# One subtraction moved from VectorE to GpSimd, and the router's Exp put ahead of the attention's start signals

## The chip, the cores and the metric

The kernel runs on one core of a Trainium2 chip. The metric is the time of one execution on the device in microseconds (us); the median of three runs stands for the kernel.

## The reference

One transformer block on a single sequence of 2048 tokens with 128 channels, in float32. The input is layer-normalised; the result goes into two branches, and their outputs are added to the input:

```
xn = layernorm(x)                                # 2048 x 128
q, k, v = split(xn @ W_attn.T + b_attn)          # 16 heads of 8 channels
att = softmax(causal(q k^T / sqrt(8)))           # 2048 x 2048 for each head
attention = (att @ v) @ W_proj.T + b_proj
probs = softmax(xn @ choice_w.T)                 # router: 8 experts
G, I = top_k(probs of each expert, 512)          # each expert picks 512 tokens
ffn = scatter_add(I, G * (silu(xn[I] @ w1) @ w2))
out = x + attention + ffn
```

## The kernel before, in words

The tokens lie in 16 tiles of 128 (NT), and in 4 chunks of 512 (NC). The program of each engine is written out by hand in one block, and semaphores alone order the engines against each other. The work has a preparation and then four passes, one for each group of four heads.

**Preparation.** Layer norm, transposes, and the products q, k and v. The score products are to be made in bf16 without loss, so q and k (`qT` and `kT`, 128 x 2048, float32) are each split into three bf16 parts (`parts`): part 0 is the cast of the number, part 1 the cast of what is left, part 2 what is left after that. The columns are cut in two pieces, `PIECES[0]` (512 columns) and `PIECES[1]` (1536 columns). ScalarE makes the casts (`cast(side, i, part)`, L619, the instruction at L626; side 0 is k, side 1 is q, i is the piece). The subtractions (`remainder(side, i, part)`, L772, the instruction at L777) are VectorE's, but for the query side of piece 0, which GpSimd does (L532). Here `remainder(1, 1, 0)` writes qT less its part 0 back to qT, and raises the semaphore `s_rem[1][1]`, for which ScalarE's cast of part 1 waits; `remainder(1, 1, 1)` subtracts that part in turn, writes part 2 and raises `s_cast[1][1]`. Piece 1's instructions have 128 x 1536 elements.

The sync queue stores all parts to DRAM (`store_parts`, L369) in the order part 0 of k, part 0 of q, part 1 of k, and so on, first columns 512 to 1023 of piece 1 and then the rest, and stages them from there into `q_aug` and `k_aug` (L321, L338), chunk by chunk. A bound on the scores is shared between partitions by GpSimd's partition_all_reduce (L535); from it VectorE makes a flag (L805). If the flag is set, TensorE, VectorE and the sync queue run a second way to find the shifts; with this data it isn't, and the engines read it (L824 on VectorE, L1120 on TensorE, L397 on the sync queue) and branch past that code.

**The router.** TensorE multiplies xn with the router's weights (the logits, L1110). VectorE takes the maximum (L811) and subtracts it (L812), ScalarE makes the Exp (L673), VectorE sums (L816), inverts (L817) and multiplies (L818). Then VectorE reads the flag, copies the first group's values (L1007) and enters the first group.

**The groups.** Each group goes through 40 steps (k). In each, TensorE makes the scores of two pairs of heads (L1146), ScalarE exponentiates them (L691), VectorE masks the tiles on the diagonal (L998), and TensorE multiplies with the values (L1163). Beside the steps of the first group VectorE and TensorE search, bit by bit, for each expert's threshold (L890 to L897 and L1171); beside the second the lists of tokens are built, beside the last two the experts run. TensorE's scores wait for `s_exp`, which ScalarE raises once by hand (L670) ahead of the first group, and then with every exponential. ScalarE also raises `s_pfree` by hand (L671).

**Order on the engines around the change.** ScalarE's queue, from L661: casts and roots of piece 1, the table of Exp with a small activation (L667), the casts of part 1 (k, then q), the two increments, the wait for L812, Exp (L673), a wait for the shifts, then the groups. VectorE's queue, from L801: `remainder(0, 1, 0)`, shifts, flag, `remainder(1, 1, 0)`, `remainder(0, 1, 1)`, then L811, L812, `remainder(1, 1, 1)`, L816, L817, L818. GpSimd's queue, from L534: the reduction (L535), the addition of the projection's bias to the residual (L542, 128 x 2048, float32), a wait for all parts to be in DRAM, and the memset and filling of the payload table for the lists (L546 to L560).

Of the kernel before, what the change touches and what calls it, by code (L numbers as in the profile page):

```python
# [10 lines left out]
ALU = mybir.AluOpType  # L11
ACT = mybir.ActivationFunctionType
# [3 lines left out]
def block_kernel(nc, x, w_attn, b_attn, w_proj, b_proj, choice_w, w1, w2, out):  # L16
# [10 lines left out]
    PIECES = [(0, N), (N, T)]  # L27
# [63 lines left out]
    with ctx:  # L91
        def sb(name, shape, dt=F32):
            return ctx.enter_context(nc.sbuf_tensor(name, shape, dt))

        def sem(name):
            return ctx.enter_context(nc.semaphore(name))
# [15 lines left out]
        qT = sb("qT", [P, T])  # L112
        kT = sb("kT", [P, T])
        parts = sb("parts", [P, 2, 3, T], BF16)
# [31 lines left out]
        r_p = sb("r_p", [P, NT, E])  # L146
# [86 lines left out]
        s_lmax = sem("logits_centred")  # L233
        s_lexp = sem("logits_exp")
# [5 lines left out]
        s_shift = sem("shift_ready")  # L240
        SIDES = ("k", "q")
        s_cast = [[sem(f"{x}_part_cast{i}") for i in range(2)] for x in SIDES]
        s_rem = [[sem(f"{x}_remainder{i}") for i in range(2)] for x in SIDES]
# [55 lines left out]
        def flat(i):  # L299
            return bank[i // 2][:, i % 2, :]  # L300
# [183 lines left out]
        def _(pool):  # L484
# [43 lines left out]
            a, b = PIECES[0]  # L528
# [9 lines left out]

            pool.wait_ge(s_bias, 48)
            pool.tensor_tensor(x_sb[:, :, :], x_sb[:, :, :], b_o[:, :].unsqueeze(1).broadcast_to([P, NT, C]), ALU.add)\  # L542
                .then_inc(s_base, 1)
# [64 lines left out]
        @block.scalar  # L608
        def _(act):
            def deviation(c):  # L610
                ns = slice(TPC * c, TPC * (c + 1))
                act.wait_ge(s_var, c + 1)
                act.activation(rstd[:, ns], mv[:, ns, 1], ACT.Sqrt, bias=EPS).then_inc(s_std, 1)

            def copy_xnT(c):
                act.wait_ge(s_xt_ps, c + 1)
                act.activation(xnT[:, c * N:(c + 1) * N], flat(3 * (c % 2) + 2), ACT.Copy).then_inc(s_xt, 1)  # L617

            def cast(side, i, part):  # L619


                a, b = PIECES[i]
                src = (kT, qT)[side]
                if part >= 1:
                    act.wait_ge(s_rem[side][i], part)
                act.activation(parts[:, side, part, a:b], src[:, a:b], ACT.Copy).then_inc(s_cast[side][i], 1)  # L626

            def root(c):
                act.wait_ge(s_mm, c + 1)
                act.activation(bound[:, c * N:(c + 1) * N], bound_sq[:, c * N:(c + 1) * N], ACT.Sqrt)\  # L630
                   .then_inc(s_mb, 1)

            deviation(0)
            deviation(1)
            copy_xnT(0)
            deviation(2)
            deviation(3)
            for c in range(NC):
                if c + 1 < NC:
                    copy_xnT(c + 1)  # L640
                if c == 0:
                    act.wait_ge(s_bias, 48)
                act.wait_ge(s_qkv_ps, c + 1)

                cs = slice(c * N, (c + 1) * N)
                for side, (dst, ready) in enumerate(((kT, s_k), (qT, s_q))):
                    src = flat(3 * (c % 2) + 1 - side)
                    act.activation(sq[:, side, cs], src, ACT.Square, bias=b_qk[:, 1 - side:2 - side])\
                       .then_inc(s_sq, 1)
                    act.activation(dst[:, cs], src, ACT.Identity, bias=b_qk[:, 1 - side:2 - side]).then_inc(ready, 1)  # L650
                if c < 2:
                    if c == 0:
                        act.wait_ge(s_k, 1)
                        act.wait_ge(s_q, 1)
                    for side in range(2):
                        cast(side, 0, c)
                if c >= 2:
                    root(c - 2)
            act.wait_ge(s_k, NC)
            act.wait_ge(s_q, NC)  # L660
            cast(0, 1, 0)  # L661
            root(NC - 2)
            cast(1, 1, 0)
            root(NC - 1)

            act.wait_ge(s_ident, 1)
            act.activation(unread[:, :], ident[:, 0:1], ACT.Exp)  # L667
            for side in range(2):
                cast(side, 1, 1)
            act.sem_inc(s_exp, SB)  # L670
            act.sem_inc(s_pfree, PB)  # L671
            act.wait_ge(s_lmax, 1)
            act.activation(r_p[:, :, :], r_p[:, :, :], ACT.Exp).then_inc(s_lexp, 1)  # L673
            act.wait_ge(s_shift, 2)

            def expert_tanh(x, i):
                if i % TPE in H_TURN:
                    e, f = EPG * x + i // TPE, H_TURN.index(i % TPE)
                    act.wait_ge(s_hread, FH * e + f + 1)
                    act.activation(th[:, f, :], hx[:, f, :], ACT.Tanh, scale=0.5).then_inc(s_th, 1)  # L680

            def group(g, extra=None):
                for u in range(NU):
                    c, j = STEPS[u // 2]
                    off = max(0, j - TPC * c) * P
                    p = u % 2
                    act.wait_ge(s_sready, NU * g + u + 1)
                    if p == 0:

                        act.wait_ge(s_pfree, NS * g + u // 2 + 1)  # L690
                    act.activation(probs[:, (u // 2) % PB, 2 * p:2 * p + 2, off:N],  # L691
                                   scores[u % SB][:, :, off:N], ACT.Exp, scale=SCALE).then_inc(s_exp, 1)
                    if extra and p == 0 and u // 2 - 2 in EXPERT_STEPS:
                        extra(EXPERT_STEPS.index(u // 2 - 2))

            with act.Fori(0, EXPERT_G) as g:
                group(g)
            with act.Fori(0, G - EXPERT_G) as x:

                group(x + EXPERT_G, lambda i: expert_tanh(x, i))  # L700

        @block.vector
        def _(dve):
# [68 lines left out]
            def remainder(side, i, part):  # L772
                a, b = PIECES[i]
                src = (kT, qT)[side]
                dve.wait_ge(s_cast[side][i], part + 1)
                dst, done = ((src, s_rem), (parts[:, side, 2, :], s_cast))[part]
                dve.tensor_tensor(dst[:, a:b], src[:, a:b], parts[:, side, part, a:b], ALU.subtract)\  # L777
                   .then_inc(done[side][i], 1)
# [10 lines left out]
            for c in range(NC):  # L789
# [3 lines left out]
                if c >= 1:  # L793
# [9 lines left out]
            shifts(1, NC)  # L803
            dve.wait_ge(s_fall, 1)
            dve.tensor_scalar(flag[:, :], flag_max[:, 1:2], BOUND_LIMIT ** 2, None, ALU.is_gt).then_inc(s_flag, 1)  # L805
            remainder(1, 1, 0)
            remainder(0, 1, 1)

            dve.wait_ge(s_logit, 1)
            logits = flat(6)[:, 0:NT * E].rearrange("p (n e) -> p n e", e=E)  # L810
            link(dve.reduce_max(g_red[:, :], logits, AX.X))  # L811
            dve.tensor_tensor(r_p[:, :, :], logits, g_red[:, :].unsqueeze(2).broadcast_to([P, NT, E]),  # L812
                              ALU.subtract).then_inc(s_lmax, 1)
            remainder(1, 1, 1)
            dve.wait_ge(s_lexp, 1)
            link(dve.reduce_sum(g_red[:, :], r_p[:, :, :], AX.X))  # L816
            link(dve.reciprocal(g_red[:, :], g_red[:, :]))  # L817
# [498 lines left out]
```

## Time and profile before

| | us |
|---|---|
| median of three runs | 376.79 |
| the three runs | 376.79, 381.35, 376.44 |
| the profiled execution's own time | 376.79 |
| its span, first to last instruction | 374.7 |
| TensorE matmul busy | 326.4 |
| ScalarE busy | 295.5 |
| VectorE busy | 218.5 |
| GpSimd busy | 126.5 |

The profile is of one execution. An engine's busy time is the time in which one of its instructions ran; an engine's sequencer, which reads registers, branches and waits on semaphores, is not in it and is shown as DVEq, POOLq and so on. Rows of the timeline give the start in us from the span's start, the duration in us, engine, line, operation, what is written and read, and the count; in brackets stand the idle time of the engine before it and what ended it. The clock granted to TensorE is given in tenths of 2.4 GHz.

### The profile page before, as it was taken

The page shows a single profiled execution, that of the slowest core. Times are in us where ns is not written, and L with a number is a line of the kernel's source. Part 1 is how long each engine was busy: PE and PEld are TensorE (multiplying, and loading weights), DVE is VectorE, ACT ScalarE, POOL GpSimd, SP SyncE. Part 2 cuts the span into 40 slices and gives each one's busy share as a digit, 9 for nine tenths or more (in the row PEclk, how much of TensorE's full clock was granted, in tenths as well). Part 3 has the DMA queues.
Part 4 walks back from the last instruction along what each step waited for, and adds up shares of the span by engine and source line. Part 5 has one row for each costly group of instructions (what it writes and reads, how often), then busy time and mean ns, then how long its engine had stood idle before and what let it go on. Part 6 is the DMA issues. An engine that isn't in the chain of part 4 may idle for free.

```text
span 374.7 us, 7404 instructions
## 1 busy us (share of the span) xinstructions
PE 326.4 (87%) x2453; PEld 109.5 (29%) x2453; DVE 218.5 (58%) x606; ACT 295.5 (79%) x376; POOL 126.5 (34%) x122
## 2 busy tenths in 40 slices
PE   0774848899999699999998989999999899999972
PEld 0442702122222122222222232424242233232362
DVE  4849987866766888669657353342255432526443
ACT  1297729589899688988997989899979899898800
POOL 8420243800000000038830008584868041606150
PEclk9999559699999999999999999999999999999996
DMA  6044575710110210014422113151436131312057
GB/s 169 0 167 117 159 274 209 210 52 0 52 46 22 71 52 24 29 30 132 117 65 71 53 33 52 53 107 52 83 88 128 42 73 14 49 39 21 7 89 224
DMA packets 33679, 30.69 MB, mean 82 GB/s; under 512 B 3688, under 2 KB 28480, under 8 KB 33648
## 3 DMA queue, kind: packets, MB, share of 16 engines
q1 hardware_dynamic: 27248, 24.00, 19.9%
q0 software_dynamic: 6400, 6.30, 10.4%
q8 instruction: 17, 0.28, 0.3%
q14 instruction: 14, 0.11, 0.1%
HBM read 14.36 MB, written 15.93 MB: 81 GB/s over the span
## 4 chain that ended last, share of the span: by engine, by line
PE 69%; DVE 16%; ACT 5%; issue 4%; DMA 4%; POOL 1%; POOLq 1%; DVEq 0%; SPq 0%; ACTq 0%
PE bank L1163 31%; PE bank L1146 20%; PE bank L1232 5%; PE bank L1224 5%; DVE probs L998 4%; ACT probs L691 3%; PE bank L1196 2%; DVE onehot L941 2%; PE bank L1110 2%; DMA x_sb<-in_L_attn_x_dram 1%; DVE cand L895 1%; DMA xn<-total_dram 1%; DMA total_dram<-m_space,token 1%; PE bank L1171 1%; PE bank L1074 1%
## 5 line engine op out<-in xcount | busy, mean ns | idle before, releaser
L691 ACT ACTIVATE probs<-bank 128x1024 f32<-128x1024 f32 (+3 forms) x320 | 264.0, 934 | 41.2 <-PE bank L1146 39.2
L1163 PE MATMUL bank<-probs,v_grp 128*32 128x512 f32 (+3 forms) x1280 | 153.7, 553 | 12.5 <-DVE probs L998 11.8
L1146 PE MATMUL bank<-q_aug,k_aug 51*128 51x512 bf16 (+3 forms) x640 | 106.8, 358 | 3.2 <-ACT probs L691 2.9
L600 POOL DMA_INDIRECT total_dram<-m_space,token x32 | 50.4, 1575 | 93.7 <-DVE m_space L986 86.4
L998 DVE TENSOR_TENSOR probs<-probs,causal 128x256 f32<-128x256 f32 x128 | 50.6, 425 | 37.8 <-ACT probs L691 37.1
L1146 PEld LDWEIGHTS bank<-q_aug,k_aug 51*128 51x128 bf16 x640 | 27.6, 93 | 149.4 <-ACT probs L691 109.7
L941 DVE TENSOR_SCALAR onehot<-slot_iota,slot 128x512 bf16<-128x512 f16 x128 | 37.0, 357 | 9.7 <-PE bank L1196 9.7
L1163 PEld LDWEIGHTS bank<-probs,v_grp 128*32 128x32 f32 x1280 | 25.4, 108 | 51.2 <-DVE probs L998 19.1
L577 POOL DMA_DIRECT2D w_x<-in_L_ffn_w_dram x8 | 7.5, 943 | 90.7 <-DVE gate L960 90.7
L580 POOL DMA_INDIRECT parts<-xn_dram,token x32 | 31.8, 992 | 9.7 <-issue 9.7
L974 DVE COPY m_space<-bank 128x512 f32<-128x512 f32 x16 | 11.0, 687 | 24.2 <-PE bank L1224 24.2
L1232 PE MATMUL bank<-w_x,hT 128*128 128x128 f32 x128 | 18.5, 288 | 2.6 <-DVE hT L979 2.6
L1014 DVE COPY y_acc<-bank 128x512 f32<-128x512 f32 x16 | 11.1, 691 | 14.2 <-PE bank L1163 14.2
L1224 PE MATMUL bank<-xgT,w_x 128*128 128x512 f32 x32 | 18.0, 645 | 0.0
L1232 PEld LDWEIGHTS bank<-w_x,hT 128*128 128x128 f32 x128 | 15.5, 191 | 6.1 <-issue 3.1
L890 DVE TENSOR_REDUCE passed<-bank 128x8 f32<-128x128 f32 x30 | 8.7, 289 | 14.6 <-PE bank L1171 14.6
L1196 PE MATMUL bank<-onehot,parts 128*32 128x512 bf16 x128 | 12.8, 389 | 1.9 <-DVE onehot L941 1.9
L986 DVE TENSOR_TENSOR m_space<-bank,gate 128x512 f32<-128x512 f32 x8 | 5.5, 690 | 13.4 <-PE bank L1232 13.4
L979 DVE SCALAR_TENSOR_TENSOR hT<-th,m_space 128x512 f32<-128x512 f32 x16 | 11.0, 685 | 4.1 <-ACT th L680 4.1
L680 ACT ACTIVATE th<-m_space 128x512 f32<-128x512 f32 x16 | 10.3, 642 | 0.0
L1074 PE MATMUL bank<-xnT,wT 128*128 128x512 f32 x16 | 9.5, 722 | 0.8 <-ACT xnT L617 0.8
L897 DVE TENSOR_TENSOR above<-r_p,cand 128x128 bf16<-128x128 f32 x30 | 8.9, 296 | 1.0
(128 smaller groups left out, 237.7 us busy)
## 6 DMA issues: line engine op xcount, KB each, us to landing
y_dram<-y_acc SPq DMA_DIRECT2D x16, 256.0 KB, 2.2
q_aug<-product_dram SPq DMA_DIRECT2D x32, 96.0 KB
k_aug<-product_dram SPq DMA_DIRECT2D x32, 96.0 KB, 2.4
w_x<-in_L_ffn_w_dram POOLq DMA_DIRECT2D x16, 128.0 KB, 2.8
product_dram<-parts SPq DMA_DIRECT2D x4, 384.0 KB, 3.2
product_dram<-parts SPq DMA_DIRECT2D x6, 256.0 KB, 3.0
product_dram<-parts SPq DMA_DIRECT2D x2, 768.0 KB, 4.8
x_sb<-in_L_attn_x_dram SPq DMA_DIRECT2D x4, 256.0 KB, 4.7
```

Source lines behind the costliest of these rows:

```text
L580: pool.indirect_dma_start(x_got[:, i, t, :], None, xn_dram, bass.IndirectOffsetOnAxis(ap=token[:, e, t:t + 1], axis=0))\
L600: pool.indirect_dma_start(total_dram, bass.IndirectOffsetOnAxis(ap=token[:, e, t:t + 1], axis=0), y_exp[:, e % 2, t, :], None, compute_op= ...
L691: act.activation(probs[:, (u // 2) % PB, 2 * p:2 * p + 2, off:N], scores[u % SB][:, :, off:N], ACT.Exp, scale=SCALE).then_inc(s_exp, 1)
L941: last = dve.tensor_scalar(onehot[:, i % 2, a, :], slot_iota[:, :], slot[:, n, e:e + 1], None, ALU.is_equal)
L998: dve.tensor_tensor(tile, tile, causal[:, :].unsqueeze(1).broadcast_to([P, 2, P]), ALU.min).then_inc(s_mask, 1)
L1014: dve.tensor_copy(y_acc[:, c % 2, :], acc).then_inc(s_accfree, 1)
L1074: pe.matmul(flat(f + i), wT[:, i, :], xnT[:, c * N:(c + 1) * N], start=True, stop=True)
L1146: last = pe.matmul(scores[u % SB][:, a, off:N], k_aug[HEAD_ROWS[a], p, j * P:(j + 1) * P], q_aug[HEAD_ROWS[a], p, c * N + off:(c + 1) * N] ...
L1163: last = pe.matmul(acc[32 * h:32 * h + 32, off:N], v_grp[:, j, h, :], probs[:, k % PB, h, off:N], start=(k in CHUNK_START), stop=(k in CHU ...
L1196: last = pe.matmul(spare[PK_W * a:PK_W * (a + 1), :], payload[:, n, EPP * s + a, :], onehot[:, i % 2, a, :], start=(n == 0), stop=(n == NT ...
L1224: pe.matmul(spare, w1_x[:, i, f * P:(f + 1) * P], xgT[:, :], start=True, stop=True)\
L1232: last = pe.matmul(spare[:, t * C:(t + 1) * C], hT[:, f, t * P:(t + 1) * P], w2_x[:, i, f, :], start=(f == 0), stop=(f == FH - 1))
```

## The change

Three edits. The first remainder of the query side of piece 1 goes from VectorE to GpSimd, which does it between the reduction (L535) and the addition of the bias (L542). The second remainder of the query side, VectorE's, goes from behind L812 to a place ahead of L811, right behind the key side's. On ScalarE the two increments by hand come after the router's Exp instead of before the wait for L812, and the wait for the shifts is dropped.

```diff
@@ GpSimd, behind L535
+            a, b = PIECES[1]
+            pool.wait_ge(s_cast[1][1], 1)
+            pool.tensor_tensor(qT[:, a:b], qT[:, a:b], parts[:, 1, 0, a:b], ALU.subtract).then_inc(s_rem[1][1], 1)
             pool.wait_ge(s_bias, 48)
             pool.tensor_tensor(x_sb[:, :, :], x_sb[:, :, :], b_o[:, :].unsqueeze(1).broadcast_to([P, NT, C]), ALU.add)\
                 .then_inc(s_base, 1)
@@ ScalarE, L667
             act.activation(unread[:, :], ident[:, 0:1], ACT.Exp)
             for side in range(2):
                 cast(side, 1, 1)
+            act.wait_ge(s_lmax, 1)
+            act.activation(r_p[:, :, :], r_p[:, :, :], ACT.Exp).then_inc(s_lexp, 1)
+
+
             act.sem_inc(s_exp, SB)
             act.sem_inc(s_pfree, PB)
-            act.wait_ge(s_lmax, 1)
-            act.activation(r_p[:, :, :], r_p[:, :, :], ACT.Exp).then_inc(s_lexp, 1)
-            act.wait_ge(s_shift, 2)
@@ VectorE, L803
             shifts(1, NC)
             dve.wait_ge(s_fall, 1)
             dve.tensor_scalar(flag[:, :], flag_max[:, 1:2], BOUND_LIMIT ** 2, None, ALU.is_gt).then_inc(s_flag, 1)
-            remainder(1, 1, 0)
-            remainder(0, 1, 1)
+            for side in range(2):
+                remainder(side, 1, 1)
 
             dve.wait_ge(s_logit, 1)
             logits = flat(6)[:, 0:NT * E].rearrange("p (n e) -> p n e", e=E)
             link(dve.reduce_max(g_red[:, :], logits, AX.X))
             dve.tensor_tensor(r_p[:, :, :], logits, g_red[:, :].unsqueeze(2).broadcast_to([P, NT, E]),
                               ALU.subtract).then_inc(s_lmax, 1)
-            remainder(1, 1, 1)
             dve.wait_ge(s_lexp, 1)
```

## Rows read from the trace of the kernel before

**Rows 1.** The page: span, busy times, and TensorE's clock in 40 slices of 9.37 us.

```profile
span 374.7 us, 7404 instructions
...
PE 326.4 (87%) x2453; PEld 109.5 (29%) x2453; DVE 218.5 (58%) x606; ACT 295.5 (79%) x376; POOL 126.5 (34%) x122
...
PEclk9999559699999999999999999999999999999996
```

**Rows 2.** Timeline of TensorE, 43 to 53 us.

```profile
43.85 1.35 PE L1146 MATMUL bank<-q_aug,k_aug 51*128 51x512 bf16 x6
...
52.56 1.94 PE L1163 MATMUL bank<-probs,v_grp 128*32 128x512 f32 x8 [5.40 <-DVE probs L998]
```

**Rows 3.** Timeline of VectorE, 40 to 52 us.

```profile
40.35 1.74 DVE L777 TENSOR_TENSOR qT<-qT,parts 128x1536 f32<-128x1536 f32 x1
42.02 1.74 DVE L777 TENSOR_TENSOR parts<-kT,parts 128x1536 bf16<-128x1536 f32 x1
43.87 0.29 DVE L811 TENSOR_REDUCE g_red<-bank 128x16 f32<-128x128 f32 x1
44.20 0.29 DVE L812 TENSOR_TENSOR r_p<-bank,g_red 128x128 f32<-128x128 f32 x1
44.40 1.75 DVE L777 TENSOR_TENSOR parts<-qT,parts 128x1536 bf16<-128x1536 f32 x1
46.07 0.28 DVE L816 TENSOR_REDUCE g_red<-r_p 128x16 f32<-128x128 f32 x1
46.38 0.25 DVE L817 RECIPROCAL g_red<-g_red 128x16 f32<-128x16 f32 x1
46.67 4.57 DVE L818 TENSOR_TENSOR r_p<-r_p,g_red 128x128 f32<-128x128 f32 x1
51.32 0.43 DVE L1007 COPY v_grp<-v_all 128x512 f32<-128x512 f32 x1
```

**Rows 4.** The chain of waits, 46 to 53 us: start, length, what.

```profile
48.10 2.81 issue
50.92 0.02 DVEq L859
```

**Rows 5.** Timeline of GpSimd, 20 to 60 us.

```profile
25.47 1.15 POOL L532 TENSOR_TENSOR parts<-qT,parts 128x512 bf16<-128x512 f32 x1 [2.60 <-ACT parts L626]
37.81 2.44 POOL L535 PARTITION_ALL_REDUCE flag_max<-flag_max  x1 [11.18 <-DVE flag_max L801]
46.60 4.49 POOL L542 TENSOR_TENSOR x_sb<-x_sb,b_o 128x2048 f32<-128x2048 f32 x1 [6.35 <-issue]
```

**Rows 6.** Instructions of L542 and L535: durations in ns, first and last start.

```profile
L542 POOLq MODIFY_POOL_CONFIG  x2: 82/82/83, 39.5 to 39.6; - x2
...
L535 POOLq MODIFY_POOL_CONFIG  x2: 7/7/7, 26.6 to 26.6; - x2
```

**Rows 7.** Timeline of ScalarE, 42 to 49 us.

```profile
42.12 1.48 ACT L626 ACTIVATE parts<-qT 128x1536 bf16<-128x1536 f32 x1 [1.27 <-DVE qT L777]
44.52 0.31 ACT L673 ACTIVATE r_p<-r_p 128x128 f32<-128x128 f32 x1 [0.91 <-DVE r_p L812]
44.78 3.83 ACT L691 ACTIVATE probs<-bank 128x1024 f32<-128x1024 f32 x5
```

**Rows 8.** Timeline of the sync queue's issues, 42 to 50 us.

```profile
42.70 4.16 SPq L369 DMA_DIRECT2D product_dram<-parts  x6
48.89 0.81 SPq L321 DMA_DIRECT2D q_aug<-product_dram  x2
```

**Rows 9.** Timeline of all engines, 61 to 67 us.

```profile
61.91 0.17 DVE L895 TENSOR_SCALAR cand<-thr 128x8 int32<-128x8 int32 x1
...
62.37 3.51 POOL L546 MEMSET parts<- 128x4096 bf16 x1 [11.29 <-DMA product_dram<-parts]
...
63.74 2.17 DVE L895 TENSOR_SCALAR cand<-thr 128x8 int32<-128x8 int32 x1
...
66.38 0.23 PE L1171 MATMUL bank<-above,ones_pp 128*128 128x128 bf16 x1 [1.64 <-DVE above L897]
```

## The prediction

> **What bounds the kernel now.** I read the page first, then the chain of waits between 36 and 53 us, then the timelines of VectorE, ScalarE, GpSimd, TensorE and the sync queue around the edited lines. The profiled execution spans 374.7 us; over most of it TensorE (87% busy) and ScalarE (79%) share the bound [rows 1]. The edit lies in the short stretch between the layer's preparation and the first group of attention, which ends when VectorE has masked the first tile (L998) and TensorE can start its value matmuls (L1163). There TensorE sits idle for 5.40 us and starts at 52.56 [rows 2]; it runs at 1.2 GHz in both slices around this place [rows 1]. What ends that wait is VectorE: L1007 begins at 51.32 and is followed at once by the mask [rows 3]. The chain leads from L1007 back through VectorE's sequencer (the load of the flag and the branch of L824 and L825, then 2.81 us in which nothing shows [rows 4]) to L818, issued at 46.67 [rows 3]. From there it goes back over L817 and L816 to the query remainder at 44.40, then L812 and L811 [rows 3]. So the softmax of the router, with one remainder in its middle, sets the start of the attention. From L818's start to L1007's start it is 51.32 - 46.67 = 4.65 us, and whatever delays L818 delays every later stage, as all of them queue behind the first group.
>
> **The change, part by part.** Times are those of the profiled execution.
>
> (1) VectorE loses the query remainder at L777, 1.74 us at 40.35 [rows 3]. GpSimd gets it, behind the reduction of L535 and ahead of L542. The decisive row is GpSimd's idle time: L535 ends at 37.81 + 2.44 = 40.25, and L542, which waits for nothing that was still under way (the biases had long been loaded), starts at 46.60 after 6.35 us put down to "issue" [rows 5]. The queue shows two MODIFY_POOL_CONFIG for L542 at 39.5, and two for L535 at 26.6, right after the last ordinary operation, where 11.18 us of idle time covered them [rows 5, 6]. I read this as a switch of GpSimd's code back from the reduction, which whatever comes next must wait out. The subtract is now next, so it starts at 46.60, not 40.3.
>
> The Trainium skill, page "GPSIMD Engine Reference", section 2.1 "Instruction dispatch", says that the first call after freshly loaded code pays about 6 us that no instruction shows. By that rule the forecast stands, without it the first rival below holds; the trace agrees with 6.35 us.
>
> Its duration: 1.15 us for 512 columns with two inputs, 4.49 us for 2048 [rows 5], so (4.49 - 1.15)/1536 = 2.17 ns a column and 1.15 + 1024 x 2.17 ns = 3.38 us for 1536. Bounds: 3.37 (three quarters of 4.49) and 3.45 (three times 1.15). It ends at 49.98.
>
> (2) ScalarE's second cast of the query side waits for this. It took 1.48 us from 42.12 [rows 7]; now it runs from 50.01 to 51.49. Queued behind it on ScalarE are the router's Exp (L673) and all score exponentials.
>
> (3) VectorE now has the key remainder (earlier than before, and of no use: its store stands behind the query's in the sync queue), then the second query remainder, which waits for that cast, and only then L811. It is ready at 51.51. But GpSimd starts L542 at 49.98 and needs 4.49 us, to 54.47. In the trace of before L818, with both inputs in SBUF, took 4.57 us where its like with the same 128 columns (L812) took 0.29; it began 0.07 us after L542 and ended at 51.24, 0.15 us after it [rows 3, 5]. The remainder too has two inputs in SBUF, so I hold it to 54.47 and add 1.75 - 0.29 + 0.15 = 1.61: it ends at 56.08. Bounds: 53.26 (not held at all) and 56.22 (its full 1.75 after L542).
>
> The Trainium skill, page "SBUF — State Buffer", section "Who interferes with whom", says that such a VectorE operation and a GpSimd operation that reads SBUF exclude each other for a whole instruction, by order of issue. It speaks against this change: by it the remainder waits 2.96 us for L542, where a mere sharing would give the second rival. The trace agrees by L818's 4.57 us, though for 128 columns only.
>
> (4) From there the steps of before, with their spacing [rows 3, 7]. The operation behind a remainder starts 0.08 before its recorded end: L811 at 56.00. L812 follows 0.33 later at 56.33, the Exp 0.32 after that at 56.65, for 0.31 to 56.96. L816 starts at 56.98, L817 0.31 later at 57.29, L818 0.29 later at 57.58. Before, the Exp was hidden beside the 1.75 us remainder; now it lies on the path. L818 is no longer held by L542, but this gives nothing back: the sequencer's way through flag and branch took until 51.3 by itself [rows 4]. With the same 4.65 us L1007 starts at 62.23. That is 62.23 - 51.32 = 10.91 us late. Bounds of the 4.65: 1.84, if the 2.81 us had come from L818's hold; above it no row speaks, and I allow a third of the 2.81 more, 5.6 in all.
>
> (5) ScalarE's increments that open TensorE's score matmuls come after the Exp, at 56.96, instead of before it (scores ran at 43.85 [rows 2]). Three pairs of score matmuls take 1.35 us [rows 2], so 0.45 each; the first exponential starts near 57.4 and the two that the mask needs end near 59.4 (five took 3.83 us [rows 7]). The mask is due after 62.23 + 0.43 us. VectorE's own delay hides this with some 3 us to spare; without that cover it would cost up to the Exp's 0.31 plus the 0.45. Removing the wait for the shifts saves nothing: VectorE had finished them before the logits.
>
> (6) The sync queue sends the second piece's parts in six transfers, the last when the second query remainder is done (46.15 before, 56.08 now: 9.93 late), then stages chunk 1 (48.89 before) [rows 8]. It moves by 9.93 us, its users by 10.91, so no staged transfer becomes late. GpSimd's memset of the payload waits for these transfers: 62.37 + 9.93 = 72.30. In the first group's own time, 10.91 later than before, that is 61.39 instead of 62.37. The threshold search's L895 at 63.74 was stretched to 2.17 us under this memset, to 65.91, and TensorE then stood 1.64 us [rows 9]. Now the L895 of one turn earlier, at 61.91 on the old axis, meets it and is held to 61.39 + 3.51 = 64.90: 2.99 us instead of 2.17, so 0.8 more. Bounds: the memset can begin anywhere in a turn of 1.83 us (from one L895 to the next), so the hold is between 3.51 - 1.83 = 1.68 and 3.51 us, which is -0.5 to +1.3. The spell at the lower clock behind that stall [rows 1] I take as equally long.
>
> Sum: 10.9 + 0.8 = 11.7 us. The span becomes 386.4. The profiled execution took 376.79 us, 2.1 more than its span, and is also the median of the three runs, so the time is 376.8 + 11.7 = 388.5 us.
>
> **The rivals.**
> (A) Not slower: the 6.35 us were no switch of code but GpSimd waiting for VectorE's two-input operations to let it in. What decides is whether the subtract starts at 40.3 or at 46.6. Then it runs to 43.66 and holds the key remainder until 45.27; the cast ends at 45.17, the second query remainder at 46.94, L811 starts at 46.86, L818 at 48.44, L1007 at 53.09: +1.8 us, 378.6, not to be told from no change. If L542 gets in before the key remainder (43.66 to 48.15), it is +6.3, or 383.1. For it: VectorE was busy almost throughout. Against it: between 43.76, where the key remainder ends, and 44.40 no operation with both inputs in SBUF ran, and GpSimd did not start [rows 3, 5]; and the configuration rows stand just there [rows 6].
> (B) L542 does not hold the remainder, but runs beside it: 53.26 in place of 56.08, 2.8 us less. 385.7 us. For it: the hold was seen on a short operation only. Against it: L818 ended only with L542.
> (C) The 2.81 us behind the branch go, since no hold of L818 stands beside them: 388.5 - 2.8 = 385.7 us. Against it: semaphore instructions of the sequencer ran from 50.92, before L818 had ended at 51.24 [rows 4].
> (D) Faster: the stall and the low clock both disappear because the attention starts on an undisturbed VectorE. The whole 5.40 us idle and the 1.64 us stall would give 369.8 us. Nothing speaks for it, as the moved work is put in front of the router's softmax.
>
> **How the numbers follow.** The forecast has 0.70, A 0.09, B 0.09, C 0.07, D 0.02, and 0.03 is for longer delays, as a longer spell at the low clock. The likeliest case's own range: the memset's term moves it by -1.3 to +0.5 and the way to L1007 by up to +0.9, so 387.2 to 389.9, with 1 us of scatter 386 to 391. B and C (385.7) lie inside the whole range, with that scatter below them and more above: 384 to 391.5; A, D and a little more stay outside. A measurement of this kernel can tell about 2% (7.5 us) from no change, so the border is 384.3: slower 0.86 (forecast, B, C and the delays are 0.89, less 0.03 that scatters below), within 2% 0.12 (A and that scatter), faster 0.02 (D and its neighbours).
>
> **What would show it.** In the profile after, GpSimd's row for the subtract should start near 46.6 with 3.4 us, L542 near 50.0; the cast near 50.0; the second query remainder should be recorded with 4.5 us rather than 1.75; L818 near 57.6 with 0.3; TensorE's first L1163 near 63.5 after an idle time of about 5 us, and another of about 13 us between the logits and the first scores. A subtract at 40.3 proves A; a remainder of 1.75 at 51.5 proves B; L1007 less than 2 us behind L818 proves C. I am wrong altogether if TensorE's first L1163 is not late by more than 7 us, or if a later stage gives the delay back.

## The result, and the profile after

The changed kernel is slower: 389.73 us (median of 4 runs, 389.05 to 390.9) against 376.62 us (median of 4), a ratio of 1.032 with a 95% interval of 1.024 to 1.041. The forecast was 388.5 us, with a range of 384.0 to 391.5. Executions of one and the same kernel differ by some us, and the longer ones have the lower mean clock of TensorE: the kernel before had 23 runs in all, median 378.28 us, from 376.0 at a mean clock of 0.959 to 382.0 at 0.934. So differences of 1 to 2 us between single runs mean little here, and the rows of the trace decide. The medians below are of all runs, while the ratios leave out the slow ones, those more than 1.5% above the fastest of the same kernel. The profiled execution of the changed kernel took 392.95 us, longer than its four timed runs.

The page after (compare [rows 1]): TensorE's, ScalarE's and VectorE's busy times are within 3 us of before, so the time has come in as waiting. (GpSimd has 3.7 us more, VectorE 2.4 less.) The clock has three slices at 5 instead of two, an 8 just ahead of them, and two more at 8 further on that before has not.

```profile
span 390.8 us, 7404 instructions
...
PE 329.0 (84%) x2453; PEld 109.4 (28%) x2453; DVE 216.1 (55%) x605; ACT 296.0 (76%) x376; POOL 130.2 (33%) x123
...
PEclk9998555969999989999899999999999999999996
```

GpSimd's timeline after. L543 is the moved subtract, L545 the bias addition (compare [rows 5]).

```profile
37.82 2.44 POOL L535 PARTITION_ALL_REDUCE flag_max<-flag_max  x1 [11.18 <-DVE flag_max L805]
46.75 3.08 POOL L543 TENSOR_TENSOR qT<-qT,parts 128x1536 f32<-128x1536 f32 x1 [6.49 <-issue]
49.80 4.50 POOL L545 TENSOR_TENSOR x_sb<-x_sb,b_o 128x2048 f32<-128x2048 f32 x1
```

The idle time before the subtract is 6.49 us where L542 had 6.35, and the two configuration instructions (MODIFY_POOL_CONFIG) now carry the subtract's line (compare [rows 6]):

```profile
L543 POOLq MODIFY_POOL_CONFIG  x2: 82/82/83, 39.6 to 39.6; - x2
```

ScalarE's timeline after (compare [rows 7]): the cast waits 8.99 us for GpSimd, the router's Exp comes 12 us later than before.

```profile
49.86 1.49 ACT L629 ACTIVATE parts<-qT 128x1536 bf16<-128x1536 f32 x1 [8.99 <-POOL qT L543]
56.48 0.31 ACT L674 ACTIVATE r_p<-r_p 128x128 f32<-128x128 f32 x1 [5.13 <-DVE r_p L816]
57.38 3.84 ACT L695 ACTIVATE probs<-bank 128x1024 f32<-128x1024 f32 x5 [0.59 <-PE bank L1149]
```

VectorE's timeline after (compare [rows 3]). Between the key remainder's end, 42.66, and 51.38 it is idle for 8.72 us; then the second query remainder is recorded with 4.54 us instead of 1.75, and ends at 55.92, 1.62 us after GpSimd's addition (54.30). L821 is the old L818: 0.29 us now instead of 4.57, and nothing is gained by it, as L1010 (the old L1007) starts 4.57 us behind it where it was 4.65.

```profile
40.90 1.76 DVE L781 TENSOR_TENSOR parts<-kT,parts 128x1536 bf16<-128x1536 f32 x1 [0.46 <-ACT parts L629]
51.38 4.54 DVE L781 TENSOR_TENSOR parts<-qT,parts 128x1536 bf16<-128x1536 f32 x1 [8.72 <-ACT parts L629]
55.84 0.28 DVE L815 TENSOR_REDUCE g_red<-bank 128x16 f32<-128x128 f32 x1
...
57.42 0.29 DVE L821 TENSOR_TENSOR r_p<-r_p,g_red 128x128 f32<-128x128 f32 x1
61.99 0.43 DVE L1010 COPY v_grp<-v_all 128x512 f32<-128x512 f32 x1 [4.27 <-issue]
```

The chain of waits after, 50 to 70 us (compare [rows 4]): the gap behind VectorE's branch past the code that isn't used (L828) has grown from 2.81 to 3.07 us although nothing holds L821.

```profile
58.44 0.08 DVEq L828
58.52 3.07 issue
61.59 0.02 DVEq L862
```

TensorE's timeline after (compare [rows 2]): the scores start 12.8 us late, the first value matmul 63.23 - 52.56 = 10.67 us late.

```profile
56.64 1.36 PE L1149 MATMUL bank<-q_aug,k_aug 51*128 51x512 bf16 x6 [12.79 <-ACTq L677]
...
63.23 1.94 PE L1166 MATMUL bank<-probs,v_grp 128*32 128x512 f32 x8 [3.47 <-DVE probs L1001]
```

All engines, 70 to 84 us (compare [rows 9]): the payload's memset, the L898 (old L895) that it stretches, and TensorE's two stalls in the search.

```profile
70.83 3.51 POOL L549 MEMSET parts<- 128x4096 bf16 x1 [16.54 <-DMA product_dram<-parts]
...
72.42 1.95 DVE L898 TENSOR_SCALAR cand<-thr 128x8 int32<-128x8 int32 x1
...
74.84 0.23 PE L1174 MATMUL bank<-above,ones_pp 128*128 128x128 bf16 x1 [1.52 <-DVE above L900]
...
83.50 0.23 PE L1174 MATMUL bank<-above,ones_pp 128*128 128x128 bf16 x1 [1.46 <-DVE above L900]
```

Of the 16.1 us between the two spans the delay at the start is 10.7. The copies with which VectorE takes the sums from TensorE at the ends of the chunks (L1014 before, L1017 after) show the rest: their delay is 10.6 us at the first, 11.3 at the second (the second stall lies here) and through the rest of the first group, then 11.8, 12.5, 13.4 and 15.8 in the second group, and 16.6 by the end. The 4.5 us of the second group are in part the clock's. It fell to 0.50 twice where before has 1.00 throughout, from 142.2 to 145.6 us and from 186.5 to 189.9; that can cost at most half of each stretch, 3.4 us in all (an estimate). The delay grew from 12.4 to 13.4 us between 176 and 185.5 at a clock of 1.00, ahead of the second of them:

```profile
172.06 0.69 DVE L1014 COPY y_acc<-bank 128x512 f32<-128x512 f32 x1 [0.55 <-PE bank L1163]
```
```profile
185.47 0.69 DVE L1017 COPY y_acc<-bank 128x512 f32<-128x512 f32 x1 [1.57 <-PE bank L1166]
```

The two stretches after, then two stretches before, all of equal length. The first pair is the same work; in the second the work has shifted by 12.4 to 13.4 us at its start and not by 16, so only its clock is to be compared. (Columns: stretch, length, busy time of TensorE's matmuls and weight loads, VectorE, ScalarE, GpSimd, granted clock, DMA share, GB/s.)

```profile
138.30:148.20 9.90, 8.12 (x70) 2.03 (x71) 8.61 (x30) 6.33 (x10) 0.00 (x0) 0.83 0.14 49
182.90:192.80 9.90, 7.90 (x60) 1.61 (x59) 5.88 (x19) 7.38 (x8) 8.09 (x10) 0.83 0.43 122
```
```profile
127.00:136.90 9.90, 7.52 (x74) 2.05 (x72) 9.18 (x32) 7.52 (x11) 0.00 (x0) 1.00 0.14 49
166.90:176.80 9.90, 9.21 (x88) 2.38 (x84) 9.08 (x30) 8.21 (x12) 7.91 (x9) 1.00 0.41 129
```

Such a stretch isn't peculiar to the changed kernel. The kernel before without VectorE's branch (experiment 6) has one from 136.0 to 139.4 us, an 8 in its row, while the changed kernel in experiments 3 and 4 has none in the second group:

```profile
PEclk9999556959999989999999999999999999999995
```

### The profile page after: what moved, and what is told of

It is laid out like the page before. It is cut to its first block, busy times and chain, and to the rows that moved or that the text cites. A ratio compares the mean times of both kernels' runs of the same rounds, so it can differ in the third digit from the quotient of the medians.

```text
span 390.8 us, 7404 instructions
## 1 busy us (share of the span) xinstructions
PE 329.0 (84%) x2453; PEld 109.4 (28%) x2453; DVE 216.1 (55%) x605; ACT 296.0 (76%) x376; POOL 130.2 (33%) x123
## 4 chain that ended last, share of the span: by engine, by line
PE 64%; DVE 16%; ACT 6%; issue 6%; DMA 3%; POOL 2%; POOLq 0%; DVEq 0%; SPq 0%; ACTq 0%
PE bank L1166 30%; PE bank L1149 20%; PE bank L1227 4%; PE bank L1235 4%; ACT probs L695 4%; DVE probs L1001 3%; PE bank L1199 2%; DVE onehot L944 1%; DVE parts L781 1%; DVE cand L898 1%; DMA xn<-total_dram 1%; DVE xn L730 1%; PE bank L1174 1%; DMA total_dram<-m_space,token 1%; PE bank L1077 1%
## 5 line engine op out<-in xcount | busy, mean ns | idle before, releaser
L1149 PE MATMUL bank<-q_aug,k_aug 51*128 51x512 bf16 (+3 forms) x640 | 107.9, 361 | 17.3 <-ACTq L677 12.8
L1017 DVE COPY y_acc<-bank 128x512 f32<-128x512 f32 x16 | 11.1, 692 | 17.2 <-PE bank L1166 17.2
L1199 PE MATMUL bank<-onehot,parts 128*32 128x512 bf16 x128 | 13.4, 409 | 1.9 <-DVE onehot L944 1.8
L989 DVE TENSOR_TENSOR m_space<-bank,gate 128x512 f32<-128x512 f32 x8 | 5.5, 688 | 13.4 <-PE bank L1235 13.4
L629 ACT ACTIVATE parts<-qT 128x512 bf16<-128x512 f32 (+1 forms) x4 | 4.2, 1054 | 9.0 <-POOL qT L543 9.0
## 6 DMA issues: line engine op xcount, KB each, us to landing
product_dram<-parts SPq DMA_DIRECT2D x4, 384.0 KB, 3.2
```

The source lines that it names most:

```text
L1017: dve.tensor_copy(y_acc[:, c % 2, :], acc).then_inc(s_accfree, 1)
L1149: last = pe.matmul(scores[u % SB][:, a, off:N], k_aug[HEAD_ROWS[a], p, j * P:(j + 1) * P], q_aug[HEAD_ROWS[a], p, c * N + off:(c + 1) * N] ...
L1199: last = pe.matmul(spare[PK_W * a:PK_W * (a + 1), :], payload[:, n, EPP * s + a, :], onehot[:, i % 2, a, :], start=(n == 0), stop=(n == NT ...
```

## The experiments

**1. The moved subtract alone.** From the kernel before; ScalarE's order and the second remainder's place stay.

```diff
@@ GpSimd, ahead of the bias addition
+            a, b = PIECES[1]
+            pool.wait_ge(s_cast[1][1], 1)
+            pool.tensor_tensor(qT[:, a:b], qT[:, a:b], parts[:, 1, 0, a:b], ALU.subtract).then_inc(s_rem[1][1], 1)
@@ VectorE
-            remainder(1, 1, 0)
             remainder(0, 1, 1)
```

> Only the first query remainder goes to GpSimd; the second one stays behind L812 and ScalarE's order stays as it was. Theory (GpSimd's 6.4 us switch of code, 3.1 us of subtract, then the hold by the bias addition): the cast ends at 51.35, the second remainder is held until the bias addition ends near 54.3 and ends near 55.9, TensorE's first value matmul comes near 62.3, 1.0 us before that of the changed kernel, so 388.7 us. Rival (the delay comes from the new order of the softmax and of the start signals): within 2 us of the kernel before, 377 to 379.

Measured: 390.77 us (388.94 to 390.87), ratio 1.029 (1.023 to 1.035), 2.1 us above the time expected. VectorE's and TensorE's timelines:

```profile
52.26 4.55 DVE L780 TENSOR_TENSOR parts<-qT,parts 128x1536 bf16<-128x1536 f32 x1 [6.85 <-ACT parts L629]
```
```profile
62.94 1.94 PE L1165 MATMUL bank<-probs,v_grp 128*32 128x512 f32 x8 [8.23 <-DVE probs L1000]
```

This execution's reduction began 0.91 us later than the changed kernel's (38.73 against 37.82), so on the changed kernel's axis the value matmul is at 62.0, near the 62.3 expected. This one edit carries the loss. The scores began at 50.91, 5.7 us earlier than in the changed kernel, and it didn't help.

**2. The other two edits alone.** The cut shows VectorE's part against the changed kernel.

```diff
@@ GpSimd: as before the change; ScalarE: as changed; VectorE:
-            for side in range(2):
-                remainder(side, 1, 1)
+            remainder(1, 1, 0)
+            remainder(0, 1, 1)
+            remainder(1, 1, 1)
```

> The other two edits alone: all remainders on VectorE, the second query remainder ahead of the logits' maximum, the start signals behind the Exp. Theory: L818 starts near 46.9 instead of 46.67, TensorE's first value matmul 0.3 us later than before, time 376.9, not to be told from before. Rival (the late start signals or the Exp now on the path cost something): scores start 2.1 us later than before, and if that were on the path the time would be 378 to 379.

Measured: 379.29 us against 379.13 in the same comparison, ratio 0.999 (0.993 to 1.005). TensorE's first value matmul:

```profile
46.20 1.36 PE L1147 MATMUL bank<-q_aug,k_aug 51*128 51x512 bf16 x6 [2.31 <-ACTq L674]
...
53.03 1.93 PE L1164 MATMUL bank<-probs,v_grp 128*32 128x512 f32 x8 [3.71 <-DVE probs L999]
```

It is 0.47 us later than before, the scores 2.35 us, and the time doesn't tell it from no change. The late start signals are hidden.

**3. The bias addition out of the way**, in the changed kernel.

```diff
+            pool.wait_ge(s_rp, 1)
             pool.wait_ge(s_bias, 48)
             pool.tensor_tensor(x_sb[:, :, :], x_sb[:, :, :], b_o[:, :].unsqueeze(1).broadcast_to([P, NT, C]), ALU.add)\
```

> The changed kernel, with GpSimd's bias addition made to wait for the router's softmax, so that it can't hold the second query remainder. Theory: that remainder is recorded with 1.75 us from 51.4 instead of 4.54, L818 comes 2.8 us earlier near 54.6, and the bias addition (54.9 to 59.4) then stands at most 0.3 us before the first mask: TensorE's first value matmul near 60.6, time about 387.1. Rival (the hold is no full exclusion): no change of L818, 389.7.

Measured: 386.61 us (385.82 to 387.22), ratio 1.019 (1.013 to 1.025). VectorE, then TensorE:

```profile
51.31 1.76 DVE L782 TENSOR_TENSOR parts<-qT,parts 128x1536 bf16<-128x1536 f32 x1 [8.86 <-ACT parts L630]
...
54.58 0.29 DVE L822 TENSOR_TENSOR r_p<-r_p,g_red 128x128 f32<-128x128 f32 x1
59.01 0.74 DVE L1011 COPY v_grp<-v_all 128x512 f32<-128x512 f32 x1 [4.13 <-issue]
```
```profile
60.57 1.93 PE L1167 MATMUL bank<-probs,v_grp 128*32 128x512 f32 x8 [3.64 <-DVE probs L1002]
```

The remainder has its own 1.76 us again, and the start comes 2.7 us earlier, so GpSimd's addition had held the remainder for 2.8 us. The addition now stretches the copy of the values from 0.43 to 0.74 us, as expected.

**4. The reduction taken out**, in the changed kernel. The sharing of the maximum between partitions is left out.

```diff
-            pool.partition_all_reduce(flag_max[:, 1:2], flag_max[:, 0:1], H, bass.bass_isa.ReduceOp.max)\
-                .then_inc(s_fall, 1)
+            pool.tensor_copy(flag_max[:, 1:2], flag_max[:, 0:1]).then_inc(s_fall, 1)
```

> The changed kernel with GpSimd's cross-partition reduction replaced by an ordinary copy of each partition's own maximum (so the sharing between partitions is left out; the flag comes out the same). Theory (the 6.4 us are a switch of code that the reduction brings): the subtract starts near 39.3, right after the first key remainder, and ends near 42.4; the bias addition then ends near 48.5 and holds the second query remainder, which ends near 50.2; L818 near 51.7, TensorE's first value matmul near 57.5, 5 us after that of before and 5.7 us before that of the changed kernel; time about 384. Rival (the idle time has nothing to do with the reduction): the subtract still starts 6 us late, near 44 to 46.7, time 387 to 390.

Measured: 385.03 us (383.21 to 389.12), ratio 1.014 (1.007 to 1.020). GpSimd, then VectorE:

```profile
38.27 1.65 POOL L535 COPY flag_max<-flag_max 16x1 f32<-16x1 f32 x1 [11.12 <-DVE flag_max L804]
39.88 3.08 POOL L542 TENSOR_TENSOR qT<-qT,parts 128x1536 f32<-128x1536 f32 x1
42.94 4.49 POOL L544 TENSOR_TENSOR x_sb<-x_sb,b_o 128x2048 f32<-128x2048 f32 x1
```
```profile
39.80 8.44 DVE L773 TENSOR_SCALAR shift<-probs 16x1536 bf16<-16x1536 f32 x1
48.23 1.74 DVE L780 TENSOR_TENSOR parts<-kT,parts 128x1536 bf16<-128x1536 f32 x1
49.90 1.74 DVE L780 TENSOR_TENSOR parts<-qT,parts 128x1536 bf16<-128x1536 f32 x1
```

With the reduction gone the 6.4 us are gone: the subtract starts as the operation before it ends. So the reduction brings the idle time; that it is a switch of code remains the reading of [rows 6]. What I had not expected is which operation pays: the shifts (L773), 0.94 us of work, are recorded with 8.44 us, over both GpSimd operations, and every remainder waits behind them. Both remainders are done at 51.64, where 50.2 was expected, and TensorE's first value matmul comes at 59.40, where 57.5 was: 3.8 us earlier than in the changed kernel instead of 5.7.

**5 and 6. VectorE without flag and branch**, in the changed kernel and in the kernel before. Left out is VectorE's side of the way not taken.

```diff
-            dve.wait_ge(s_flag, 1)
-            loose = dve.value_load(flag[0:1, 0:1], min_val=0, max_val=1)
-            with dve.If(loose > 0):
...
             dve.sem_inc(s_accfree, 1)
```

> The changed kernel without VectorE's read of the flag and its branch (so VectorE's side of the second way to find the shifts is left out; it isn't taken with this data). Theory (flag and branch take 4.3 us of VectorE's sequencer whatever GpSimd does): the copy of the values follows L821 within 0.5 us, near 57.8; then the exponentials, opened only at 56.6, are what the mask waits for, to 59.3, and TensorE's first value matmul comes near 60.1, 3.1 us earlier than in the changed kernel; time about 386.5. Rival (the gap is something else, as a slow transfer of instructions that comes anyway): 389.7.

> The kernel before, without VectorE's read of the flag and its branch (the same part left out). Theory: the branch lies beside GpSimd's hold of L818, which lasts until 51.2 by itself, so the copy of the values starts near 51.3 as before and the first value matmul near 52.5; no change, within 0.3 us. Rival (the sequencer's way is the only cover, and L818's long record doesn't bind): the copy starts near 47.5 and the time falls by 3 to 4 us.

Measured: 387.63 us (381.95 to 389.33), ratio 1.014 (1.005 to 1.024), for the first, where the ratio rests on two of the four runs, 381.95 and 386.71; 379.22 us against 378.28, ratio 1.002 (0.999 to 1.006), for the second. VectorE in the first, then TensorE:

```profile
57.96 0.29 DVE L821 TENSOR_TENSOR r_p<-r_p,g_red 128x128 f32<-128x128 f32 x1
58.41 0.43 DVE L974 COPY v_grp<-v_all 128x512 f32<-128x512 f32 x1
...
71.56 3.59 DVE L862 TENSOR_SCALAR cand<-thr 128x8 int32<-128x8 int32 x1
```
```profile
60.46 1.94 PE L1130 MATMUL bank<-probs,v_grp 128*32 128x512 f32 x8 [0.15 <-DVE probs L965]
...
75.62 0.29 PE L1138 MATMUL bank<-above,ones_pp 128*128 128x128 bf16 x1 [3.06 <-DVE above L864]
```

The copy follows L821 after 0.45 us, so flag and branch made up the 4.57. The start gains 2.8 us; in this execution 1.6 of it was lost again by the second sum copy (87.25 against 88.41), as the memset now met a threshold operation from its beginning to its end (3.59 us instead of 1.95) and TensorE stood 3.06 us. VectorE in the second:

```profile
47.00 4.25 DVE L818 TENSOR_TENSOR r_p<-r_p,g_red 128x128 f32<-128x128 f32 x1
51.17 0.41 DVE L971 COPY v_grp<-v_all 128x512 f32<-128x512 f32 x1
```

TensorE's first value matmul comes at 52.41 (52.5 expected, 52.56 before). In the kernel before two waits of almost equal length lay side by side, the branch and GpSimd's hold of L818. Taking the branch away gives nothing.

**7. The memset in eight pieces**, back to back, in the kernel before.

```diff
-            pool.memset(payload[:, :, :, :], 0.0).then_inc(s_route, 1)
+            for n in range(0, NT, 2):
+                last = pool.memset(payload[:, n:n + 2, :, :], 0.0)
+            last.then_inc(s_route, 1)
```

> The kernel before, with GpSimd's memset of the payload (3.51 us) cut into eight pieces back to back. Theory 1 (GpSimd lets VectorE in between two of its operations): no L895 is stretched beyond 0.6 us, TensorE's stall of 1.64 us at 66.38 and the low clock behind it go, 2 to 4 us less. Theory 2 (VectorE is held over adjacent operations too, as its shift operation was over two of them where the reduction was replaced by a copy): L895 is still stretched by about 2 us and the time stays.

Measured: 377.18 us (median of twelve runs, 372.62 to 383.13) against 378.28; the ratio, over eight of the twelve, is 0.992 (0.987 to 0.997). So the whole time isn't told from no change at 2%, and how much of the 2 to 4 us expected came in is left open by it: 1.1 us by the medians, 3 by the ratio. All engines, 62 to 68 us:

```profile
62.85 3.81 POOL L547 MEMSET parts<- 128x512 bf16 x8 [11.14 <-DMA product_dram<-parts]
...
64.45 0.34 DVE L897 TENSOR_SCALAR cand<-thr 128x8 int32<-128x8 int32 x1
```

The trace is clearer. The first of my two theories holds for these writes: the stretched operation is down from 2.17 to 0.34 us, no stall is left at this place, and the second sum copy comes at 74.30 instead of 77.14. In the fourth experiment VectorE wasn't let in between two operations that read two inputs; what makes the difference was not tried.

**8. A version meant to beat both**, from the kernel before: the bias addition ahead of GpSimd's first remainder, the rest of the softmax behind the first mask, the memset cut with waits between the pieces.

```diff
@@ GpSimd, ahead of piece 0's remainders (the addition goes from its old place)
+            pool.wait_ge(s_xn, NC)
+            pool.wait_ge(s_bias, 48)
+            pool.tensor_tensor(x_sb[:, :, :], x_sb[:, :, :], b_o[:, :].unsqueeze(1).broadcast_to([P, NT, C]), ALU.add)\
+                .then_inc(s_base, 1)
@@ VectorE, search(k): the lines of L816 to L818 (they go from their old place)
                 if k == 0:
+                    dve.wait_ge(s_lexp, 1)
+                    link(dve.reduce_sum(g_red[:, :], r_p[:, :, :], AX.X))
...
+                    dve.wait_ge(s_rp, 1)
```

> A version meant to beat both, made from the kernel before: the bias addition goes to GpSimd's idle time ahead of piece 0's remainders (17.2 to 21.7), so that nothing of GpSimd holds VectorE behind 46; the router's sum, inverse and product go behind the first group's copy of the values and first mask, so that flag and branch pass beside the last query remainder; and the memset is cut into eight with a wait between pieces. Theory: copy of the values near 48.9, first value matmul near 50.1 instead of 52.56, 2.4 us less, and 1.5 to 3 us less from the memset: 4 to 5 us less than before. Rival (the time is set by TensorE's clock, which varies by run more than this): gain under 2 us and inside the scatter.

Measured: 372.01 us (369.6 to 373.58) against 378.28, ratio 0.982 (0.976 to 0.988), so 6 us less than before (4 to 5 expected) and 18 less than the changed kernel. VectorE, the chain of waits, TensorE:

```profile
44.56 1.75 DVE L782 TENSOR_TENSOR parts<-qT,parts 128x1536 bf16<-128x1536 f32 x1
49.41 0.43 DVE L1013 COPY v_grp<-v_all 128x512 f32<-128x512 f32 x1 [3.10 <-issue]
```
```profile
45.46 3.55 issue
```
```profile
50.65 1.94 PE L1169 MATMUL bank<-probs,v_grp 128*32 128x512 f32 x8 [3.33 <-DVE probs L1004]
```

The start comes 1.9 us earlier and not 2.4, as the gap behind the branch was 3.55 us this time. Most of the rest is from the search, where nothing stretches a threshold operation between 62 and 75 us beyond 0.29: the fourth sum copy, near the end of the first group, comes at 121.65 instead of 126.47, so 4.8 of the 5.7 us between the spans are won by then. The edits were not tried one by one here.

## Why the prediction was right, and where it was off

**GpSimd's 6.35 us (step 1).** Right, at 6.49. Rival A is out twice: VectorE was idle from 42.66 and GpSimd still started at 46.75; and without the reduction the idle time went (experiment 4). The subtract took 3.08 us, not 3.38; the straight line through 512 and 2048 columns overstated it.

**Cast and hold (steps 2 and 3).** Cast at 49.86 (50.01 forecast), remainder done at 55.92 (56.08). Rival B is out: experiment 3 took the hold away and 2.8 us with it.

**Softmax and branch (step 4).** The old L818 at 57.42 (57.58), the old L1007 at 61.99 (62.23), the first value matmul 10.67 us late (10.91). Rival C is out: with no hold the gap was 3.07 us, not 0. Experiments 5 and 6 show what step 4 only argued, that branch and hold covered each other.

**Start signals (step 5).** Hidden, as forecast; experiment 2 shows it at 0.47 us, and experiment 5 shows the exponentials taking over as the last wait once the branch is gone.

**The memset (step 6).** This is the step that failed. It was to come at 72.30 and to hold a threshold operation for 2.99 us, 0.8 more than before. It came at 70.83 and held one for 1.95, and the stall was 1.52 us where it had been 1.64, so at this place nothing was lost against before. The memset follows the landing of the stores, and I had moved the whole queue by the last remainder's 9.93 us. In fact the stage that follows that remainder was issued 1.74 us after it, against 2.74 before [rows 3, 8]:

```profile
57.66 0.81 SPq L321 DMA_DIRECT2D q_aug<-product_dram  x2
```

My reading is that with 8 us of waiting the other stores of its batch had landed. Two more kernels bear this reading: in experiment 3 the batch was spread out in the same way and the stage came 1.74 us behind the remainder (54.81), in experiment 4 the six stores were issued within 3.66 us and it came 4.90 behind (56.54). A second stall of 1.46 us came later, where two threshold operations were recorded with 1.02 and 0.99 us beside GpSimd's later work (L569), and the first group became 0.6 us longer all the same. So the 0.8 of the sum stood near the right size by luck. The low clock beside the search did last as long as before, 6.8 us, though in two parts.

**The rest.** The forecast difference was 11.7 us; measured were 13.1 against the runs beside it, and 11.45 against the median of all 23 runs of before. The forecast started from 376.8, near the lower end of those 23, and that a forecast to 1.2 us came of it is partly luck. Its sum covers the start and the search, 11.3 us in the trace; the 4.5 us that the profiled execution lost in the second group no step foresaw. The four timed runs had mean clocks of 0.928 to 0.934, where the kernel before had 0.934 to 0.959 over its 23. Part of this is the wait itself: in the profiled executions the clock is at 0.50 from about 37 us to 57 before and to 67 after. The clock also differs without the change: in experiment 6's execution it stayed at 0.50 until 64.3 us, although the value matmuls began at 52.41, and the second sum copy came 3.1 us later than before (80.25). Why it falls in the second group, whose idle time just ahead is the same as before at the first stretch (1.27 and 1.28 us), and what the further 1 us at full clock is, stays open; no run was made for it.

## What to carry to other kernels

Before work is moved to GpSimd, read what stands ahead of it there: behind a cross-partition reduction the first ordinary operation waited 6.0 to 6.6 us in the eight kernels where such a one followed, idle time that had cost nothing while no one needed GpSimd. Then ask which VectorE operations its reads will hold, and who waits for those. Where a wait is to be removed, look for a second one of the same length beside it (here hold and branch, 4.6 us each). Removing the branch alone gave nothing; where the hold was gone too, it gave 2.8 us.

## What the runs showed of the hardware

A VectorE operation of 0.94 us was held for 8.44 us over two adjacent GpSimd operations (experiment 4). The Trainium skill, page "SBUF — State Buffer", section "Who interferes with whom", has the operation that issues first keep the shared ports for its whole instruction; the trace agrees for one instruction (1.75 us became 4.54 behind one addition) and shows in experiment 4 that the end of an instruction need not let the other engine in. The recorded start doesn't tell who waits: there the held operation is recorded from 39.80, GpSimd's from 39.88. Between eight adjacent memsets of GpSimd VectorE did get in, 0.34 us instead of 2.17 (experiment 7). Behind VectorE's branch past unused code the chain of waits had 2.81, 3.07 and 3.55 us in which nothing shows; in the changed kernel, where nothing was held beside it, taking out flag and branch brought 4.57 us down to 0.45 (experiment 5).
